# A four-layer graph network: in the third layer, maxima and minima taken of the gathered rows instead of the messages

**Trace summary.** One profiled execution on the slowest core, in us unless ns is written; L12 is line 12 of the kernel. 1 busy time (PEld: TensorE's weight loads), 2 busy tenths in 40 slices (PEclk: granted clock), 3 DMA queues, 4 the chain that ended last, 5 costly groups with the idle time before them and its releaser, 6 DMA issues. The chain is left out here.

```text
span 2742.1 us, 38055 instructions
## 1 busy us (share of the span) xinstructions
PE 1836.7 (67%) x7436; PEld 1242.7 (45%) x7436; DVE 1482.9 (54%) x2766; ACT 541.6 (20%) x899; POOL 1190.0 (43%) x1314
## 2 busy tenths in 40 slices
PE   4000004977688687689955677777777878599997
PEld 4000003655455476355534454455454545366664
DVE  7778898755465423022226777777777777301111
ACT  0500001211122121011113333333333333100000
POOL 4375887777777100400016545444444444400110
PEclk9999999988798898799975677878788899899998
DMA  5887703744445410999925222222222222398885
GB/s 216 319 329 284 264 1 99 205 130 144 144 151 185 146 36 29 300 315 322 322 81 124 73 67 74 62 65 64 63 65 63 65 64 55 109 290 256 263 265 170
DMA packets 311960, 430.64 MB, mean 157 GB/s; under 512 B 32936, under 2 KB 284147, under 8 KB 305120
## 3 DMA queue, kind: packets, MB, share of 16 engines
q1 hardware_dynamic: 265760, 346.13, 37.8%
q0 software_dynamic: 46144, 83.84, 11.3%
HBM read 332.94 MB, written 97.01 MB: 157 GB/s over the span
## 5 line engine op out<-in xcount | busy, mean ns | idle before, releaser
L193 POOL DMA_INDIRECT big_a<-p_dram,pna_stage x464 | 439.8, 948 | 451.1 <-DVE z L1413 368.2
L196 POOL DMA_INDIRECT dense<-dense_stage x456 | 472.9, 1037 | 160.0 <-issue 133.3
L610 PE MATMUL banks<-turned_w,xg 128*128 128x320 f32 x1000 | 317.1, 462 | 117.3 <-DVEq L763 105.0
L1517 PE MATMUL banks<-ident,m 128*128 128x128 f32 x904 | 182.4, 337 | 196.9 <-ACT m L1461 196.9
L598 PE MATMUL banks<-ident,wt 128*128 128x128 f32 x625 | 108.4, 314 | 291.0 <-DMA wt<-dense 289.4
L1590 PE MATMUL banks<-wt,big_b 128*128 128x320 f32 x1000 | 285.8, 446 | 24.3 <-DMA big_b<-x_dram 20.3
L610 PEld LDWEIGHTS banks<-turned_w,xg 128*128 128x128 f32 x1000 | 191.2, 204 | 205.5 <-issue 155.1
L775 DVE TENSOR_TENSOR big_b<-big_b,banks 128x640 f32<-128x640 f32 x250 | 205.1, 820 | 136.3 <-PE banks L610 102.3
L1420 DVE TENSOR_TENSOR banks<-z,banks 128x256 f32<-128x256 f32 x452 | 194.0, 429 | 131.5 <-DVE z L1413 79.0
L1590 PEld LDWEIGHTS banks<-wt,big_b 128*128 128x128 f32 x1000 | 189.0, 190 | 120.0 <-issue 28.7
L598 PEld LDWEIGHTS banks<-ident,wt 128*128 128x128 f32 x625 | 97.8, 207 | 316.9 <-issue 304.3
(11 more groups left out here) (252 smaller groups left out, 2396.7 us busy)
## 6 DMA issues: line engine op xcount, KB each, us to landing
wt<-dense SPq DMA_DIRECT2D x375, 640.0 KB, 5.7
dense<-zeros SPq DMA_DIRECT2D x50, 1600.0 KB, 17.0
big_a<-p_dram,pna_stage POOLq DMA_INDIRECT x464, 2.7
dense<-dense_stage POOLq DMA_INDIRECT x456
big_b<-in_xT SPq DMA_DIRECT2D x1, 3200.0 KB, 12.0
big_c<-in_x SPq DMA_DIRECT2D x1, 3200.0 KB, 14.7
x_dram<-x1g SPq DMA_DIRECT2D x5, 640.0 KB, 3.3
big_b<-x_dram POOLq DMA_DIRECT2D x5, 640.0 KB, 8.7
```

The source lines that it names most:

```text
L193: return nc.gpsimd.indirect_dma_start(to, None, table, IndirectOffsetOnAxis(ap=index, axis=0))
L196: return nc.gpsimd.indirect_dma_start(table, IndirectOffsetOnAxis(ap=index, axis=0), rows, None, **how)
L610: last = nc.tensor.matmul(banks[:, 4 + 2 * h + half, 0:HGT], xg[:, h * P:(h + 1) * P], turned_w[:, q, half * HGT:(half + 1) * HGT], start= ...
L1517: last = nc.tensor.matmul(bank[:, (2 * part + c) * P:(2 * part + c + 1) * P], data[:, u, c * P:(c + 1) * P], ident[:, :], start=False, sto ...
```

**Old kernel.**

| what | us |
|---|---|
| median of 3 runs | 2748.47 (2743.22 to 2752.21) |
| profiled execution: its time, its span | 2743.79, 2742.1 |
| TensorE busy in the span | 1836.7 (67%) |
| VectorE busy in the span | 1482.9 (54%) |
| ScalarE busy in the span | 541.6 (20%) |
| GpSimd busy in the span | 1190.0 (43%) |

**Reference program.**

```python
z = jnp.concatenate([h[src_idx], h[dst_idx]], axis=1)
m = jax.nn.relu(z @ pre_W + pre_b)
deg_safe = jnp.maximum(deg, 1.0)[:, None]
s = jax.ops.segment_sum(m, dst_idx, num_segments=n)
mean = s / deg_safe
sq_mean = jax.ops.segment_sum(m * m, dst_idx, num_segments=n) / deg_safe
std = jnp.sqrt(jax.nn.relu(sq_mean - mean * mean) + EPS)
mx = jnp.where(has, jax.ops.segment_max(m, dst_idx, num_segments=n), 0.0)
mn = jnp.where(has, jax.ops.segment_min(m, dst_idx, num_segments=n), 0.0)
agg = jnp.concatenate([mean, mx, mn, std], axis=1)
scaled = jnp.concatenate([agg, agg * amp, agg * att], axis=1)
h_t = jax.nn.relu(jnp.concatenate([h, scaled], axis=1) @ post_W + post_b)
out = jax.nn.relu(h_t @ mix_W + mix_b)
```

**Patch.**

- The maximum and minimum are taken of the gathered rows themselves, 512 elements in one instruction each, into accumulators with two slots (one PSUM bank each). Once for each tile the two slots are combined and `q` is added; the relu is applied by ScalarE where it copies the transposed extremes.
- A slot without an edge points at the row's first source again, so that it can't change an extreme; in the sums it is masked by the `scale` operand of ScalarE's relu, which therefore takes one instruction to a slot in place of one to a pair.
- A ring slot of GpSimd is released by the two extremes, no longer by the addition that makes `z`.
- In the epilogue two additions leave VectorE (own term `big_d` and the mixing bias) and become products on TensorE; the mixing product moves to the end of TensorE's epilogue, and VectorE's first norm instruction reads PSUM directly.
- The table stage at the start of the program gets four small instructions for each group of 5 tiles.

```diff
+                    base = work[:, at, 0:1].to_broadcast(wide)
+                    s(nc.vector.tensor_copy(first_src[:, at], work[:, at, 0]))
+                    s(nc.vector.tensor_tensor(again[:, :, :], work[:, at, :], base, ALU.subtract))
+                    s.settle()
+                    s(nc.vector.tensor_tensor(again[:, :, :], again[:, :, :], valid[:, at, :], ALU.mult))
+                    s.settle()
+                    s(nc.vector.tensor_tensor(again[:, :, :], again[:, :, :], base, ALU.add))
...
-                        s(nc.vector.tensor_copy(pna_index[:, units], work[:, t, :]))
-                        s(nc.vector.tensor_scalar(pna_pen[:, units], valid[:, t, :], 2 * LOW, -2 * LOW, ALU.mult, ALU.add))
+                        s(nc.vector.tensor_copy(pna_index[:, units], again[:, t % GT, :]))
+                        s(nc.vector.tensor_copy(pna_ok[:, units], valid[:, t, :]))
...
-        mx, mn = banks[:, 2, 0:D], banks[:, 2, D:2 * D]
-        q_at = banks[:, 3, 0:D]
-        turned5, mixed, htt_at = banks[:, 4, :], banks[:, 5, 0:D], banks[:, 5, D:2 * D]
+        mx, mn = (banks[:, b, :].rearrange("p (u d) -> p u d", u=2) for b in (2, 3))
+        turned5, htt_at = banks[:, 4, :], banks[:, 4, 0:D]
+        q_at = banks[:, 5, 0:D]
+        mixed = banks[:, 7, D:2 * D]
...
-                    hold(pool, z_ready, it * RING + (j + 1))
+                    hold(pool, run_done, it * (2 * RING) + (2 * j + 2))
...
-                    s(nc.vector.tensor_tensor(ht[:, :], banks[:, 6, 0:D], big_d[:, t * D:(t + 1) * D], ALU.add))
+                    s(nc.vector.tensor_copy(ht[:, :], banks[:, 6, 0:D]))
...
-                def take_mixed(t):
+                def moments(t):
                     dve.wait_ge(mix_psum, t + 1)
                     if t > 0:
                         dve.wait_ge(x3_ready, t)
-                    nc.vector.tensor_tensor(y5[:, :], mixed, bmix[:, :], ALU.add).then_inc(mix_read, 1)
-
-                def moments(t):
+                    nc.vector.scalar_tensor_tensor(y5[:, :], mixed, 0.0, big_c[:, t * D:(t + 1) * D], ALU.max, ALU.add
+                                                   ).then_inc(mix_read, 1)
                     dve.wait_ge(mix_read, t + 1)
-                    s(nc.vector.scalar_tensor_tensor(y5[:, :], y5[:, :], 0.0, big_c[:, t * D:(t + 1) * D], ALU.max, ALU.add))
-                    s.settle()
                     s(nc.vector.bn_stats(bn[:, 0, :], y5[:, :]))
...
-                            dve.wait_ge(ends_ready, 2 * t)
-                        s(nc.vector.memset(mx, 0.0))
+                            dve.wait_ge(ends_ready, t)
+                        s(nc.vector.memset(mx, LOW))
                         s(nc.vector.memset(mn, -LOW))
...
-                            pen_at = dve.snap(v % (PEN // 2), min_val=0, max_val=PEN // 2 - 1)
+                            row = gath[:, ds(at, 1), :].rearrange("p o (u d) -> p (o u) d", u=2)
                             hold(dve, landed, v + 2)
 
-                            hold(dve, m_ready, v + 1)
-                            zz = z[:, ds(at, 1), :].rearrange("p o (u d) -> p (o u) d", u=2)
-                            nc.vector.tensor_tensor(zz, gath[:, ds(at, 1), :].rearrange("p o (u d) -> p (o u) d", u=2),
-                                                    q_at[:, None, :].to_broadcast([P, 2, D]), ALU.add
-                                                    ).then_inc(z_ready, 1)
-                            hold(dve, z_ready, v + (RING + 1))
-                            for u in range(2):
-                                hold(dve, run_done, v * 4 + (2 * u + 1))
-                                one = z[:, ds(at, 1), u * D:(u + 1) * D].rearrange("p o d -> p (o d)")
-                                nc.vector.tensor_tensor(mx, one, mx, ALU.max).then_inc(run_done, 1)
-                                nc.vector.scalar_tensor_tensor(mn, one, pna_pen[:, ds(pen_at * 2 + u, 1)], mn,
-                                                               ALU.add, ALU.min).then_inc(run_done, 1)
+                            hold(dve, m_ready, v * 2 + 2)
+                            nc.vector.tensor_tensor(z[:, ds(at, 1), :].rearrange("p o (u d) -> p (o u) d", u=2), row,
+                                                    q_at[:, None, :].to_broadcast([P, 2, D]), ALU.add).then_inc(z_ready, 1)
+                            hold(dve, run_done, v * 2 + (2 * RING - 1))
+                            nc.vector.tensor_tensor(mx, row, mx, ALU.max).then_inc(run_done, 1)
+                            hold(dve, run_done, v * 2 + 2 * RING)
+                            nc.vector.tensor_tensor(mn, row, mn, ALU.min).then_inc(run_done, 1)
...
-                        hold(dve, run_done, dve.snap(v_reg, min_val=1, max_val=MAX_V) * 4 + 1)
-                        nc.vector.tensor_copy(extremes[:, t % 2, 0, :], mx).then_inc(ends_ready, 1)
-                        nc.vector.tensor_scalar(extremes[:, t % 2, 1, :], mn, 0.0, has[:, t:t + 1], ALU.max, ALU.mult
+                        hold(dve, run_done, dve.snap(v_reg, min_val=1, max_val=MAX_V) * 2 + 2 * RING)
+                        ends = extremes[:, t % 2, :, :]
+                        s(nc.vector.tensor_copy(ends[:, 0, :], mx[:, 0, :]))
+                        s(nc.vector.tensor_copy(ends[:, 1, :], mn[:, 0, :]))
+                        s.settle()
+                        s(nc.vector.tensor_tensor(ends[:, 0, :], mx[:, 1, :], ends[:, 0, :], ALU.max))
+                        s(nc.vector.tensor_tensor(ends[:, 1, :], mn[:, 1, :], ends[:, 1, :], ALU.min))
+                        s.settle()
+                        nc.vector.tensor_tensor(ends, ends, q_at[:, None, :].to_broadcast([P, 2, D]), ALU.add
                                                 ).then_inc(ends_ready, 1)
                     if 0 <= t - 3 < NT:
-                        take_mixed(t - 3)
+                        moments(t - 3)
                     if 0 <= t - 2 < NT:
                         second_input(t - 2)
                     if 0 <= t - 1 < NT:
                         sums_of(t - 1)
-                    if 0 <= t - 3 < NT:
-                        moments(t - 3)
                     if 0 <= t - 1 < NT:
...
-                            hold(act, z_ready, v + (RING + 1))
+                            ok_at = act.snap(v % (PEN // 2), min_val=0, max_val=PEN // 2 - 1)
+                            hold(act, z_ready, v + 1)
 
                             hold(act, m_used, v + 1)
                             hold(act, sq_ready, v + 1)
-                            nc.scalar.activation(m[:, :, :].rearrange("p u d -> p (u d)"),
-                                                 z[:, ds(at, 1), :].rearrange("p o d -> p (o d)"), ACT.Relu).then_inc(m_ready, 1)
+                            for u in range(2):
+                                nc.scalar.activation(m[:, u, :], z[:, ds(at, 1), u * D:(u + 1) * D].rearrange("p o d -> p (o d)"),
+                                                     ACT.Relu, scale=pna_ok[:, ds(ok_at * 2 + u, 1)]).then_inc(m_ready, 1)
                             hold(act, sq_used, v + 1)
-                            hold(act, m_ready, v + (ZR + 1))
+                            hold(act, m_ready, v * 2 + (2 * ZR + 2))
                             nc.scalar.activation(sq[:, :, :], m[:, :, :], ACT.Square).then_inc(sq_ready, 1)
...
-                        nc.scalar.activation(aggt[:, (t - 1) % 2, 2:6, :].rearrange("p c n -> p (c n)"), turned5, ACT.Copy
+                        nc.scalar.activation(aggt[:, (t - 1) % 2, 2:6, :].rearrange("p c n -> p (c n)"), turned5, ACT.Relu
...
+                        pe.wait_ge(mean_ready, t)
+                        if t > 1:
+                            pe.wait_ge(ht_ready, t - 1)
+                        products(t - 1, range(2))
+                        nc.tensor.matmul(banks[:, 6, 0:D], ident[:, :], big_d[:, (t - 1) * D:t * D], start=False, stop=False)
+                        pe.wait_ge(t5_read, t)
                     if 0 <= t - 2 < NT:
                         pe.wait_ge(ht_ready, t - 1)
...
+                            nc.tensor.matmul(mixed, htt[:, k * P:(k + 1) * P], wmix[:, k, :], start=k == 0, stop=False)
+                        nc.tensor.matmul(mixed, one_row[:, :], bmix[:, :], start=False, stop=True).then_inc(mix_psum, 1)
```

More of the change, by code:

```diff
@@ L132, in build @@
         pna_index = sb("pna_index", [P, PEN], I32)
-        pna_pen = sb("pna_pen", [P, PEN])
+        pna_ok = sb("pna_ok", [P, PEN])
+        first_src = sb("first_src", [P, NT])
         row_base = sb("row_base", [P, NT])
@@ L208, in build @@
         count = psb("count", [P, K])
+        again = psb("again", [P, GT, K])
         kcol = psb("kcol", [NT, 1])
@@ L755, in _ @@
                                                       ALU.mult, ALU.add))
-                            s(nc.vector.tensor_scalar(pna_pen[:, tail], dummy_at[:, 0, 0:PEN - NT * K], 0.0, -2 * LOW,
-                                                      ALU.mult, ALU.add))
```

(54 more changed lines are left out.)

**Estimate beforehand.** TensorE was to replace VectorE as the third layer's bound: 14.4 + 9.04 x 1.95 = 32.0 us a tile against 36.4, 110 us less over 25 tiles, minus about 5 for the table stage and a few for last tiles: 2645 us (2600 to 2715).

**After the run.** The edit cost 0.71% of the run time.

| | median us | lowest to highest | runs |
|---|---|---|---|
| before | 2750.34 | 2743.22 to 2753.20 | 4 |
| changed | 2770.10 | 2766.71 to 2771.80 | 4 |

The ratio is 1.0071 (95% interval 1.0055 to 1.0087): the change made the kernel 0.7% slower. The profiled execution took 2770.81 us, its span 2769.1 us.

What follows compares the result with a forecast made beforehand.

Steps and rivals of the forecast that it cites:

- The bound before the change: Third layer: VectorE sets the pace at 3.17 us a pair, 36.4 us a tile, 910 us over 25 tiles.
- VectorE's relief: Third layer: three 512-element instructions a pair, about 2.15 us in place of 3.17; VectorE alone would need 28.7 us a tile.
- That TensorE would become the bound: Third layer: TensorE's epilogue plus 9.04 pairs sets the tile at 32.0 us, 4.4 us less than before.
- less time at the low clock, as TensorE no longer idles before it: TensorE's epilogue: put at 14.4 us, from 15.1 us before, despite two more small products.
- the pair, 1.95 us: Third layer: a pair through single-buffered m takes 1.95 us, against 1.75 before, since relu takes two instructions.
- the forecast sum: Third-layer tile: 14.4 us of TensorE epilogue plus 9.04 pairs of 1.95 us, 32.0 us in all.
- The second term mis-sized: ScalarE's relu in the third layer: two instructions a pair, taking the pair from 1.75 to 1.95 us.
- The case named as the strongest for slower: Third layer: masked relu stretches pairs to 2.6 us, clock stays low; tile 39.8 us, kernel 2835 us; slower had chance 0.06.
- The table stage: Start of the program: about 5 us of the 110 us gain go back to it.

**Why the prediction was wrong.**

I forecast 2645 us (2600 to 2715), and the kernel took 2770 us. In each pair ScalarE makes m with its relu into a single buffer, TensorE transposes m, and the buffer is free again; the waits and clocks below belong to this way.

- The bound before the change was read rightly: VectorE paced the third layer at 3.17 us a pair. With TensorE's clock raised from 0.81 to 1.00 by one more product to a pair the old kernel took 2746.8 us against 2748.9, so TensorE's clock cost nothing there.
- VectorE's relief came, and was larger than said: a pair costs it 1.80 us, not 2.15. It bought nothing, because VectorE then waited 248 us for ScalarE, 9.9 us in each tile.
- That TensorE would become the bound, a tile being its epilogue plus the ways of its pairs, was right as well. With the two products that the change moved onto it left out, the third layer took 891.8 us against 930.1, and the kernel 2717.2.
- The step that failed is the clock, put as "less time at the low clock, as TensorE no longer idles before it". I let the epilogue gain by it and priced the pair, 1.95 us, at the full clock. But in each pair TensorE still waited mostly 0.67 to 0.80 us for m, the one buffer between ScalarE's relu and its own transposes, and among such pairs the granted clock fell again: it was 0.74 between 1600 and 2250, and had been 0.81. At half clock the transposes of m take 1.09 us in place of 0.63, and they lie on the way of the pair: 2.61 us. **This is the main cause of the lost gain: with one more product to a pair, into unused memory, the changed kernel held a clock of 1.00 and took 2666.8 us, 103 us less.** At that clock a tile of nine pairs takes 19.28 + 13.27 = 32.6 us; the forecast sum was 32.0, the measured tile 22.05 + 14.79 = 36.8. That 32.6 lies so near to 32.0 is in part luck: the pairs are 1.7 us dearer than I said and the epilogue 1.1 us cheaper, since its 14.4 us still held some of the low clock.
- The Trainium skill, "TensorE: Matmul & The Clock Gate", section "Part 1: The HAM clock gate (the "warmup" mystery)", has the throttled clock as the default state, which activity releases. The two stretches of a tile agree: 0.61 among the pairs, with a wait in each, 0.89 in the epilogue without one.
- The second term mis-sized is what set off the first: the masked relu. Two relus of 256 elements with a scale of their own take 0.91 us together against 0.63 for one of 512 (500 ns each, 630 for twice the elements), and from the end of the transposes to the next relu 0.48 us pass against 0.35. So the way at full clock became 2.16 us, 0.4 more than the 1.76 of before, where I had allowed 0.2. With one unmasked relu put back the changed kernel took 2581.8 us, 188 us less: 90 us are the 0.4 us a pair, and the rest fits the clock, which then stays at 0.97. Both causes hang together: with the longer way through the relus TensorE's wait was 0.80 us and the clock fell, with the shorter one it was 0.40 and the clock stayed up. Handing the two halves of m over one by one, with both masked relus kept, shortened the wait to 0.43 us, and the clock was 0.94 and the time 2664.3 us.
- As an estimate from these runs, the 125 us missing are about 103 of clock, 47 of the relus beyond what I had allowed (0.21 us x 226) and 5 of table stage, less 28 of the epilogue, which is cheaper at the full clock than I said (1.1 us x 25).
- The Trainium skill, "ScalarE: Activation LUTs", section "What ACT_TABLE_LOAD costs", gives a fixed 186 ns to an activation with immediate scale and bias, about 93 ns to each pointer operand, and 0.833 ns to an element. An estimate from that page's figures gives a relu of 256 elements 399 ns without a pointer operand and 493 with one, and a relu of 512 elements 612 ns; the traces have 500 for the masked relu of 256 and 630 for that of 512, within 3% of it.
- The case named as the strongest for slower had the mechanism, a pair stretched to 2.6 us at the low clock, and overstated its extent: a part of each tile's pairs still ran at 2.16 us, so that the mean was 22.05 / 9 = 2.45 us, and the epilogue took 14.8 us, not 16.3.
- The table stage was put at 5 us and cost 8 to 10: behind it the first layer starts at 453.95 in place of 443.95, and at 445.71 without the three new instructions that make the repeated source. The loss of 20 us itself is made up of small parts: the third layer took 930.1 us against 927.7, the table stage the 8 to 10, and some 15 us more lie between the two, in a part that the change doesn't touch and that scatters from 1005.5 to 1020.3 us. Without the new table instructions the kernel isn't told from the old one (ratio 1.0022, 0.9997 to 1.0047, with ten runs from 2743.8 to 2768.8 us). So why the gain failed to come is shown, and that a small loss came in its place is only in part.

Three things stay open: why the clock stayed higher (0.80) when the two products were left out; how much of the 15 us between table and third layer is more than scatter; and what of the added product holds the clock. In the kernel before, that product held it at 1.00 though TensorE waited 1.38 us for m in about a third of the pairs, so the length of a wait alone doesn't decide it.

**What to carry to other kernels.**

When a change relieves the engine that sets the pace, price the next loop link by link: which buffer closes it, which engines it passes, and at which clock TensorE will run in it; a low clock that cost nothing before is paid in full once TensorE lies on the way. Work that is moved off the pacing engine is dear where it lands in a loop through a single buffer: the mask, moved from VectorE's minimum into ScalarE's relu, cost 188 us, about half of them by the clock that it let fall. Handing the buffer over in halves, with all work done, made a loss of 0.7% a gain of 3.0%.

**What the runs showed of the hardware that wasn't expected.**

- The granted clock fell to 1.2 GHz among pairs although no wait of TensorE's for m was longer than 1.1 us between 1600 and 2250 in the changed kernel; most were 0.67 to 0.80. With one relu and waits of mostly 0.40 us it was 0.97, with m handed over in halves and waits of mostly 0.43 us 0.94. With one more product to a pair it was 1.00, both in the changed kernel, with waits of mostly 0.36 us, and in the kernel before, where about a third were 1.38 us and some 1.6.
- More work on an engine that sets the pace made the kernel faster: one product of 128x256 to each of 226 pairs, whose row shows 135.5 us of TensorE's time, took 103 us off the whole. It fell into time in which TensorE waited.
- The same product in the kernel before changed the clock by 0.19 and the time by nothing (0.9997).
